# Taking two triangle masks off TensorE in a causal attention kernel

**Profiler page.** The page is one execution under the profiler, slowest core; times in us unless marked ns, Lnnn a source line. Parts: engine busy times, 40 slices in busy tenths (PEclk is TensorE's granted clock), DMA queues, the critical chain, the costliest instruction groups (busy, mean ns, idle before and its releaser), DMA issues. The chain is left out here.

```text
span 3820.3 us, 62157 instructions
## 1 busy us (share of the span) xinstructions
PE 3539.2 (93%) x20716; PEld 2075.5 (54%) x20716; DVE 2430.6 (64%) x4220; ACT 1417.1 (37%) x1873; POOL 1943.8 (51%) x1276
## 2 busy tenths in 40 slices
PE   8999997999999999999999999999999984778876
PEld 6888884444554445454455545545555431466664
DVE  4333335777777677677677766767767733477776
ACT  2222221445444444444444544444444450111111
POOL 0000004466566565565656656556565660377776
PEclk9999997999999999999999999999999997899999
DMA  4554544131322313123122131322313104333442
GB/s 174 190 182 169 187 181 112 46 76 32 78 55 71 74 33 84 43 74 73 46 70 66 52 74 46 79 51 58 73 46 79 35 12 172 107 131 135 139 140 72
DMA packets 213045, 345.31 MB, mean 90 GB/s; under 512 B 19828, under 2 KB 56692, under 8 KB 212264
## 3 DMA queue, kind: packets, MB, share of 16 engines
q1 hardware_dynamic: 212776, 341.76, 30.3%
HBM read 205.37 MB, written 134.23 MB: 89 GB/s over the span
## 5 line engine op out<-in xcount | busy, mean ns | idle before, releaser
L800 DVE TENSOR_REDUCE maxima<-ps_side 128x1 f32<-128x512 f32 (+3 forms) x2560 | 1462.0, 601 | 528.0 <-PE ps_side L985 322.7
L750 POOL TENSOR_TENSOR probs<-probs 128x2048 f32<-128x2048 f32 (+1 forms) x320 | 1181.9, 3694 | 877.7 <-PE ps_top L1031 877.7
L896 ACT ACTIVATE probs<-ps_scores 128x1024 f32<-128x1024 f32 (+3 forms) x1280 | 1097.9, 894 | 1223.8 <-PE ps_scores L964 617.9
L985 PE MATMUL ps_side<-k_stack,q_stack 96*128 96x512 f32 (+3 forms) x2560 | 972.0, 428 | 26.1 <-DMA k_stack<-qk_scr 12.5
L985 PEld LDWEIGHTS ps_side<-k_stack,q_stack 96*128 96x128 f32 x2560 | 464.0, 192 | 693.3 <-DVE maxima L800 524.1
L964 PE MATMUL ps_scores<-q_stack,k_stack 98*128 98x512 f32 (+3 forms) x2560 | 792.0, 400 | 31.4 <-issue 28.6
L1031 PE MATMUL ps_top<-probs,v_in 128*32 128x512 f32 (+3 forms) x5120 | 601.5, 542 | 0.0
L964 PEld LDWEIGHTS ps_scores<-q_stack,k_stack 98*128 98x128 f32 x2560 | 477.5, 196 | 130.1 <-issue 59.7
L1045 PE MATMUL ps_bottom<-probs,ones 128*32 128x512 f32 (+1 forms) x2560 | 314.2, 563 | 1.7 <-POOL probs L750 1.7
L147 POOL TENSOR_TENSOR var_eps<-moments,eps 128x4 f32<-128x4 f32 x16 | 3.2, 201 | 498.7 <-DVE moments L166 498.7
L988 PE MATMUL ps_side<-mask_qk,ident_b 128*128 128x128 bf16 x1024 | 238.6, 234 | 0.0
(11 more groups left out here) (161 smaller groups left out, 4037.8 us busy)
## 6 DMA issues: line engine op xcount, KB each, us to landing
qk_scr<-qk_out SPq DMA_DIRECT2D x128, 512.0 KB, 2.8
q_stack<-qk_scr SPq DMA_DIRECT2D x192, 256.0 KB, 4.2
k_stack<-qk_scr SPq DMA_DIRECT2D x192, 256.0 KB, 6.1
x_in<-in_L_attn_x SPq DMA_DIRECT2D x32, 1024.0 KB, 10.7
att_scr<-att_out SPq DMA_DIRECT2D x64, 512.0 KB, 2.8
attT<-att_scr SPq DMA_DIRECT2D x32, 1024.0 KB, 8.7
v_scr<-v_out SPq DMA_DIRECT2D x64, 256.0 KB, 2.0
v_in<-v_scr SPq DMA_DIRECT2D x16, 1024.0 KB, 10.6
```

The costliest lines, as they stand in the source:

```text
L750: pool.tensor_tensor(probs[:, one, :, w0:CH], probs[:, one, :, w0:CH], probs[:, other, :, w0:CH], ALU.add).then_inc(pair_summed, 1)
L800: nc.vector.tensor_reduce(maxima[:, u.step % TC, h, tb, sc + 1:sc + 2], ps_side[:, u.bank, 0:width], AX.X, ALU.max).then_inc(side_read, 1)
L896: nc.scalar.activation(probs[:, probs_buffer(ls, j), 2 * pair:2 * pair + 2, w0:CH], ps_scores[:, pair, :, w0:CH], ACT.Exp, scale=SCALE).th ...
L985: last = nc.tensor.matmul(ps_side[:, u.bank, 0:width], q_stack[0:QK_ROWS, c, h, tb * P:(tb + 1) * P], k_stack[0:QK_ROWS, par, h, sc * CH:s ...
```

**Timings so far.**

- Median of 3 runs: 3818.44 us (3817.66 to 3819.26)
- Profiled execution, span: 3820.3 us
- Busy over the span: PE 93%, DVE 64%, POOL 51%, ACT 37%
- 2800 to 3100 us (attention): PE busy 297.80 of 300 us, DVE 216.38, POOL 189.54, ACT 144.24; PEclk 1.00
- Mask matmuls: L967 x1024 (scores), L988 x1024 (side tiles), 234 ns each
- DVE maximum of a side tile 128x512 (L800): 681 ns, in attention
- DVE addition 128x512 from PSUM (L843): 669 ns
- POOL affine select of 128x128, of 128x4 (setup, L692, L698): 294 ns, 200 ns
- POOL product 128x512 (L759), difference 128x512 (L764): 1277 ns, 1282 ns

**Computes.**

```python
B, T, D, HEADS = 4, 2048, 512, 16          # Dh = 32
q = (x @ Wq).reshape(B, T, H, Dh)          # k and v alike
scores = jnp.einsum('bthd,bshd->bhts', q, k)
mask = jnp.tril(jnp.ones((T, T)))
scores = scores * mask
attn = jax.nn.softmax(scores / T ** 0.5, axis=-1)
out = jnp.einsum('bhts,bshd->bthd', attn, v).reshape(B, T, D)
return out @ Wo                            # then residual, gating, layer norms
```

**Patch.** Both mask matmuls go. For a side tile that touches the diagonal, VectorE adds a bfloat16 mask (128x512, of which the last `width` columns are used) and takes the maximum in one instruction. For each of the four diagonal slots of a step, GpSimd overwrites the future part of the 128x128 corner of the four heads (128x512 elements) with zeros, after ScalarE's exponentials and before the tops, which now wait for that. In GpSimd's order these cuts stand ahead of the additions of pairs.

```diff
+            def cut_future(i, ls, j):
+                c = ls % TC
+                w0 = P * (j - RT * c)
+                corner = probs[:, probs_buffer(ls, j), :, w0:w0 + P]
+                pool.wait_ge(probs_ready, 2 * (slot_no(i, ls, j) + 1))
+                nc.gpsimd.nop(nofuse=True)
+                pool.affine_select(out=corner, in_=corner, compare_op=ALU.is_ge, fill=0.0, base=0,
+                                   pattern=[[0, HG], [1, P]], channel_multiplier=-1).then_inc(cut_ready, 1)
...
+                    if c == 0:
+                        cut_future(i, ls, 0)
                     for k in range(STEP_SLOTS[ls] // 2):
+                        for j in (2 * k + 1, 2 * k + 2):
+                            if RT * c <= j < STEP_SLOTS[ls]:
+                                cut_future(i, ls, j)
                         add_pair(i, ls, k)
...
-                nc.vector.tensor_reduce(maxima[:, u.step % TC, h, tb, sc + 1:sc + 2], ps_side[:, u.bank, 0:width],
-                                        AX.X, ALU.max).then_inc(side_read, 1)
+                found, tested = maxima[:, u.step % TC, h, tb, sc + 1:sc + 2], ps_side[:, u.bank, 0:width]
+                if masked:
+                    nc.vector.nop(nofuse=True)
+                    nc.vector.tensor_tensor_reduce(tested, tested, mask_qk[:, CH - width:CH], 1.0, FAR, ALU.add, ALU.max,
+                                                   found).then_inc(side_read, 1)
+                else:
+                    nc.vector.tensor_reduce(found, tested, AX.X, ALU.max).then_inc(side_read, 1)
...
-                    if masked:
-                        last = nc.tensor.matmul(ps_scores[:, pair, k, w0:w0 + P], ident_b[:, :], mask_kq[:, :],
-                                                start=False, stop=True)
...
-                if masked:
-                    last = nc.tensor.matmul(ps_side[:, u.bank, width - P:width], ident_b[:, :], mask_qk[:, :],
-                                            start=False, stop=True)
...
-                pe.wait_ge(probs_ready, 2 * J + 2)
+                if j >= RT * c:
+                    pe.wait_ge(cut_ready, cuts_no(i, ls, j) + 1)
+                else:
+                    pe.wait_ge(probs_ready, 2 * J + 2)
```

More of the change, by code:

```diff
@@ L507, in pair_no, with cuts_no @@
         return BODY_SLOTS // 2 * i + SLOTS_BEFORE[ls] // 2 + k
+    def cuts_no(i, ls, j):
+        return RT * step_no(i, ls) + j - RT * (ls % TC)
     def kind(i):
@@ L580, in attend @@
         later = sb("later", [P, P])
-        ident_b = sb("ident_b", [P, P], BF16)
-        mask_qk = sb("mask_qk", [P, P], BF16)
-        mask_kq = sb("mask_kq", [P, P], BF16)
+        mask_qk = sb("mask_qk", [P, CH], BF16)
         ps_scores = pb("ps_scores", [P, 2, 2, CH])
@@ L592, in attend @@
         v_loaded = [sem(f"v_loaded{p}") for p in range(2)]
-        scores_ready, probs_ready = sem("scores_ready"), sem("probs_ready")
+        scores_ready, probs_ready, cut_ready = sem("scores_ready"), sem("probs_ready"), sem("cut_ready")
         tops_done, pair_summed, bottoms_done = sem("tops_done"), sem("pair_summed"), sem("bottoms_done")
@@ L687, in _ @@
             step(pool.memset(mask_qk[:, :], 0.0))
-            step(pool.affine_select(out=mask_qk[:, :], in_=mask_qk[:, :], compare_op=ALU.is_ge, fill=FAR,
+            last_keys = mask_qk[:, CH - P:CH]
+            step(pool.affine_select(out=last_keys, in_=last_keys, compare_op=ALU.is_ge, fill=FAR,
                                     base=0, pattern=[[-1, P]], channel_multiplier=1))
@@ L693, in _ @@
                                     base=0, pattern=[[-1, P]], channel_multiplier=1))
-            step(pool.tensor_copy(ident_b[:, :], ident[:, :]))
             step(pool.memset(maxima[:, :, :, :, :], 0.0))
@@ L702, in _ @@
             step(pool.memset(k_stack[QK_ROWS:STACK, 0, :, :].bitcast(F32), 1.0))
-            step(pool.memset(mask_kq[:, :], 0.0))
-            step(pool.affine_select(out=mask_kq[:, :], in_=mask_kq[:, :], compare_op=ALU.is_ge, fill=FAR,
-                                    base=0, pattern=[[1, P]], channel_multiplier=-1))
             picked = later
@@ L796, in take_max @@
             def take_max(i, u):
-                h, tb, sc, width, _ = tile(u)
+                h, tb, sc, width, masked = tile(u)
                 dve.wait_ge(side_ready, use_no(i, u) + 1)
-                nc.vector.tensor_reduce(maxima[:, u.step % TC, h, tb, sc + 1:sc + 2], ps_side[:, u.bank, 0:width],
-                                        AX.X, ALU.max).then_inc(side_read, 1)
+                found, tested = maxima[:, u.step % TC, h, tb, sc + 1:sc + 2], ps_side[:, u.bank, 0:width]
[5 more added lines that the diff above has]
+                    nc.vector.tensor_reduce(found, tested, AX.X, ALU.max).then_inc(side_read, 1)
             def negate(i, u):
@@ L956, in take_scores @@
                 w0 = max(0, P * (j - RT * c))
-                masked = j >= RT * c
                 if j == 0 and pair == 0:
@@ L964, in take_scores @@
                     last = nc.tensor.matmul(ps_scores[:, pair, k, w0:CH], k_stack[0:STACK, par, h, j * P:(j + 1) * P],
-                                            q_stack[0:STACK, c, h, w0:CH], start=True, stop=not masked)
-                    if masked:
-                        last = nc.tensor.matmul(ps_scores[:, pair, k, w0:w0 + P], ident_b[:, :], mask_kq[:, :],
-                                                start=False, stop=True)
+                                            q_stack[0:STACK, c, h, w0:CH], start=True, stop=True)
                 last.then_inc(scores_ready, 1)
@@ L981, in max_tile @@
                 c, par = u.step % TC, u.step // TC % 2
-                h, tb, sc, width, masked = tile(u)
+                h, tb, sc, width, _ = tile(u)
                 if u.tile == 0:
@@ L985, in max_tile @@
                 last = nc.tensor.matmul(ps_side[:, u.bank, 0:width], q_stack[0:QK_ROWS, c, h, tb * P:(tb + 1) * P],
-                                        k_stack[0:QK_ROWS, par, h, sc * CH:sc * CH + width], start=True, stop=not masked)
-                if masked:
-                    last = nc.tensor.matmul(ps_side[:, u.bank, width - P:width], ident_b[:, :], mask_qk[:, :],
-                                            start=False, stop=True)
+                                        k_stack[0:QK_ROWS, par, h, sc * CH:sc * CH + width], start=True, stop=True)
                 last.then_inc(side_ready, 1)
```

**Outcome.** The edit cost 4.6% of the run time.

| | before | changed |
|---|---|---|
| Median, 5 runs each | 3818.44 us | 4001.64 us (3968.43 to 4004.26) |
| Ratio of the changed kernel to the one before | | 1.0463 [1.0441, 1.0485] |
| Profiled span | 3820.3 us | 3966.7 us |
| Mean granted clock, profiled run | 0.972 | 0.944 |

The change made the kernel 4.6% slower by the ratio, 183 us (4.8%) by the medians. The profiled execution is the fastest of the five; in the others the mean granted clock was 0.933 to 0.936.

What follows compares the result with a forecast made beforehand. TensorE was taken to bound the kernel in attention. The sum was 3818 - 165 (masks) + 20 (VectorE's form) + 176 (waits) = 3849 us; the prediction was 3845 us, range 3755 to 3920 us.

Steps and rivals of the forecast that it cites:

- GpSimd's order makes TensorE wait: Cuts late on GpSimd stall TensorE, about 5 us at c = 0, 2.8 us at c = 1; 176 us in all.
- waits that would deepen: TensorE's stalls at the late cuts deepen by some 2 us together, since TensorE comes sooner.
- the steps with c = 2 and 3: Cuts in these steps may add 1 us a group.
- The clock: TensorE in attention was taken to be at full clock; the sum has no term for the clock behind waits.
- VectorE's form: Fused masked maximum on side tiles costs perhaps 0.1 us more each, 1024 times; idle time takes most, 20 us added.
- The price of a mask matmul: Each mask removed from TensorE is worth about 0.08 us; 2048 of them 165 us (110 to 200).
- Busy almost without a gap: TensorE bounds attention, some 2500 us of the span, so a mask matmul that goes shortens the path.
- fast rival: A mask is worth 0.1 us with its weight load, stalls shrink to 7 us a group: 3740 us; chance of faster 0.31.

**Why the direction was right and the size wrong.**

**The main cause.** The kernel became 183 us slower because GpSimd makes two of the diagonal cuts of a group too late in its program, so that TensorE stands idle, and because TensorE then works for a while at half clock. Without the cuts the kernel took 3767.9 us, with them 4001.6 us: 234 us, more than the whole loss. The trace has waits of 5.0 us and 2.9 us in 15 of 16 groups, 118 us, and a few in the last group; in all TensorE waited 123 us for cuts. With TensorE kept busy through the same waits by products that nothing uses, the kernel took 3908.2 us: 93 us is the price of the lower clock. The other 18 us of the cuts are not told apart.

**That GpSimd's order makes TensorE wait: right, and a bit too large.** The prediction found the two places from the order of the code and the timeline: a cut behind the division, about 5 us, and a cut behind a 4.57 us addition and a 1.28 us subtraction, 2.8 us. The trace has 5.0 and 2.9 us. It added 3 us a group for waits that would deepen and for the steps with c = 2 and 3; these did not come, so 176 us was forecast for what is 123 us. With the cuts moved ahead of the division and the subtraction the two waits fell to 0.65 and 1.67 us, those for all cuts to 39 us, and the time to 3870.3 us.

**The clock: the step that failed.** The sum counted a wait as idle time alone and put what the clock does behind it at nothing, without a reason. In one group read in full, the granted clock was 0.50 for at least 6 us after the 5.0 us wait and for 11.6 us after the 2.9 us wait, and the matmuls of the row sums took 1.93 us in place of 1.04 us. Over all 15 groups the clock in those 11.6 us was 0.50 to 0.56 in eight and about 0.85 in seven. The price, 93 us, is what put the time out of the range: with the masks, VectorE's form and the waits as measured and the clock left out, the sum is 3818 - 82 + 31 + 123 = 3890 us, within 3755 to 3920 us. With the cuts moved, the waits fell by 84 us and the time by 131 us; a wait of 1.67 us was still followed by a clock of 0.50 to 0.57 over 11.6 us in six of 15 groups and of about 0.85 in three. The 39 us of waits and this clock (0.951 on average, 0.970 without cuts) are the parts of the remaining 102 us above the 3767.9 us that the traces show.

The trace of the kernel before had the sign of it. There TensorE waits 5.5 to 6.0 us five times in attention, two groups apart, and over the 8 us behind these waits the granted clock was 0.56 to 0.75; one of them, and the busy times of the stretch behind it:

```profile
1279.60 0.68 PE L964 MATMUL ps_scores<-q_stack,k_stack 98*128 98x384 f32 x1 [5.52 <-issue]
1279.60:1287.60 8.00, 8.00 (x39) 5.64 (x39) 2.77 (x5) 2.11 (x3) 0.00 (x0) 0.68 0.01 3
```

The Trainium skill, TensorE: Matmul & The Clock Gate, section "HAM oscillation — how this bites in real kernels", describes a kernel whose recurring waits throw TensorE back to half rate each time, so that the cost of warming up is paid over and over; the trace here agrees, with a mean clock of 0.50 to 0.74 over the 6 us behind each of the fifteen 5.0 us waits. The same section of the Trainium skill reckons the loss as half of the time spent at half rate. By that formula the profiled executions of the changed kernel and of the one with its waits filled would differ by 105 us, an estimate from the spans and mean clocks: 3966.7 x (1 - 0.944) = 222 against 3904.4 x (1 - 0.970) = 117 us. Measured, the two spans differ by 62 us. A likely reason, not tested, is that TensorE has other waits, for VectorE's banks above all, and that what runs slower in part fills those.

**The price of a mask matmul: mis-sized by half.** The prediction took 0.08 us for each of 2048, 165 us. With no mask of any kind the kernel took 3736.5 us, a gain of 82 us or 0.04 us each. Two things were off. TensorE's busy time fell by 127 us, 0.06 us a mask and not 0.08 us, by pages whose matmul ends are modelled. The 0.11 us of a bare product of 128 columns had been read from products of another kind: two score products of that width without a mask took 0.27 us in the changed kernel, 0.135 us each, which would leave 0.055 us for the mask beside them. And time freed on an engine is not all gained: of the 127 us, 38 us came back as idle time of TensorE, and the idle time of the side tiles' weight loads while VectorE empties their banks rose from 524.1 to 662.7 us. "Busy almost without a gap" did not mean that TensorE alone bounds the stage.

**VectorE's form: a little dearer.** The masked maximum is two instructions, of 496 and 141 ns on average, and with only the side tiles' masks moved to VectorE, those of the scores still on TensorE and nothing on GpSimd, the kernel took 3793.4 us, so that half of the change is a gain of 24 us. The form itself costs 31 us, against 20 us forecast: without the cuts the kernel took 3767.9 us with the masked form and 3736.5 us with the plain maximum. The second instructions alone are 1024 x 0.141 = 144 us, so most of the added work fell where it did not lengthen the kernel. The Trainium skill, VectorE: DVE Perf Modes, section "Two Vector instructions with no wait between them", says that an operation that also writes out its accumulator is two instructions; the trace agrees, with 5244 instructions on VectorE against 4220 before, 1024 more.

**The sum as measured:** 3818 - 82 (masks) + 31 (VectorE's form) + 123 (waits) + 93 (clock) + 18 (rest of the cuts) = 4001 us. It closes because the rest is what was left over, and it is one order of taking the parts apart: with the cuts alone, the side masks kept on TensorE, the kernel took 4048.8 us. The prediction's sum gave 3849 us, with 3755 to 3920 us as its range. Its errors of 83 us on the masks and 53 us on the waits pulled opposite ways, so its sum came out nearer to the time without the clock (3890 us) than its terms were to theirs, and that was luck. The slower side was not luck: the waits alone outweigh the masks. Its fast rival, whose sum is 3740 us, lay outside the range that it gave.

**What to carry to other kernels.**

When an engine with free time takes over a step of a critical chain, look at what stands ahead of that step in its program at that moment, not at its busy share: here GpSimd was about half busy and two cuts, each put one operation earlier in its program, gave back 131 us. When a change makes TensorE wait at a place where it did not, add what the granted clock does behind the wait: here it was 93 us on top of 123 us, and the clock behind the waits that the kernel already has can be read before anything is changed. Price a removed instruction by leaving it out of the kernel, or, less surely, by the distance between starts of its own neighbours, and expect part of it to turn into waits where another engine is nearly as full.

**What the runs showed of the hardware.**

- The granted clock fell for idle times as short as 2.9 us, and with the two cuts moved behind a wait of 1.67 us, with TensorE 2.53 us busy in the 4.4 us up to its end. How far and how long it is low differs between like waits: over the 11.6 us behind the 2.9 us wait it was 0.50 to 0.56 in eight groups and about 0.85 in seven, and behind the 1.67 us wait 0.50 to 0.57 in six, about 0.85 in three and 1.00 in six.
- The same changed kernel ran in 3968 to 4004 us on the mean clocks 0.944 to 0.933, a wider spread than the 3814 to 3827 us of all runs of the kernel before. The kernel with the waits filled ran on 0.966 to 0.970 and within 3906 to 3918 us.
- An affine select of 128x512 elements took 637 ns on GpSimd, half of the 1280 ns of a product of two tensors of that size.
